# A graph layer and slice attention on one core: the self-loop product moves into the main pass

## What was changed

The self-loop product leaves the preparing stage. The main pass loads x and the three bf16 parts of each tile's rows (`hrow`), adds the parts back while it transposes them (three bf16 products with an identity into one PSUM tile), copies, multiplies by `slT`, and adds x. The self-loop bias is put into a row of `slT`, with that row subtracted from the others, since the last column of a table row is held at 1. `base` is gone. Edge lists are handled 238 chunks at once, in 7 turns with one raw buffer. The split rows (`parts`) have two buffers, x has three, and a semaphore now counts turns where it counted tiles. The subtraction of the last weight row moves from GpSimd to VectorE. The output bias is loaded ahead of the 42 slice tiles in the token stage, where it was loaded in the output pass behind them.

```diff
-    base = nc.dram_tensor("base", (NP, D), F32, kind="Internal").ap()
...
-    XR = 2
+            temp, table, starts, ident, ones, acc, srcs, keys, w_sb, start_row, flag, bfull, wxs, slT):
+
+    XR = 3
     x_t = sb(scope, "p_x", [P, XR, TPT, D])
     hn = sb(scope, "p_hn", [P, 2, TPT, D])
     rest = sb(scope, "p_rest", [P, TPT, D - 1])
-    parts = sb(scope, "p_parts", [P, TPT, TW], BF16)
-    xb = sb(scope, "p_xb", [P, TPT, D])
-    own = sb(scope, "p_own", [P, 2, TPT, D])
-    hT = sb(scope, "p_hT", [P, 2, DH, P])
+    parts = sb(scope, "p_parts", [P, 2, TPT, TW], BF16)
...
+    raw = sb(scope, "p_raw", [MC, 4, 2, P], I32)
+    rows = sb(scope, "p_rows", [MC, 2, 4, 2, P])
     key = sb(scope, "p_key", [MC, 2, 2, P])
-    junk = sb(scope, "p_junk", [MC, P])
+    place = sb(scope, "p_place", [MC, 2, P])
+    junk = sb(scope, "p_junk", [MC, 2, P])
...
-            def add_x(i, k):
-
-                pool.wait_ge(own_copied, i * TPT + k + 1)
-                pool.wait_ge(xb_ok, i * TPT + k + 1)
-                nc.gpsimd.tensor_tensor(own[:, i % 2, k, :], own[:, i % 2, k, :], xb[:, k, :], ALU.add).then_inc(own_ok, 1)
-
-            for i in range(TURNS):
-                for k in range(TPT):
-                    if i:
-                        add_x(i - 1, k)
-
-                        pool.wait_ge(own_ok, (i - 1) * TPT + k + 1)
-                    if k == 0:
-                        pool.wait_ge(x_in[i % XR], (i // XR + 1) * 16)
-                    nc.gpsimd.tensor_tensor(xb[:, k, :], x_t[:, i % XR, k, :], slb[:, :], ALU.add).then_inc(xb_ok, 1)
-                if i == TURNS // 2:
-
-                    pool.wait_ge(rel_in, 16 * (DH + 1))
-                    pool.wait_ge(ones_col, 2)
-                    for h in range(DH):
-                        nc.gpsimd.tensor_tensor(w_sb[:, h, :, 0:D], w_sb[:, h, :, 0:D], w_last[:, :, :], ALU.subtract).then_inc(rel_ok, 1)
-                if i == 0:
-                    nc.gpsimd.memset(acc[:, :, :], 0.0).then_inc(acc_ok, 1)
-            for k in range(TPT):
-                add_x(TURNS - 1, k)
+            nc.gpsimd.memset(acc[:, :, :], 0.0).then_inc(acc_ok, 1)
...
+                start = rows[:, b, 0, :, 0:1]
+                nc.vector.tensor_tensor(place[:, :, :], rows[:, b, 0, :, :], start.to_broadcast((MC, 2, P)), ALU.subtract).then_inc(loc_ok, 1)
+                nc.vector.tensor_tensor(junk[:, :, :], rows[:, b, 0, :, :], rows[:, b, 3, :, :], ALU.subtract).then_inc(order_ok, 1)
+                nc.vector.tensor_copy(ends[:, 1, 2 * e:2 * e + 2], rows[:, b, 0, :, 0])
+                nc.vector.tensor_copy(ends[:, 2, 2 * e:2 * e + 2], rows[:, b, 0, :, P - 1]).then_inc(ends_ok, 1)
                 dve.wait_ge(loc_ok, e + 1)
-                nc.vector.scalar_tensor_tensor(out=key[:, b, 0, :], in0=rows[:, b, 1, :], scalar=float(LOC), in1=key[:, b, 1, :],
+                nc.vector.scalar_tensor_tensor(out=key[:, b, :, :], in0=rows[:, b, 1, :, :], scalar=float(LOC), in1=place[:, :, :],
                                                op0=ALU.mult, op1=ALU.add).then_inc(key_ok, 1)
+                dve.wait_ge(order_ok, e + 1)
+                nc.vector.tensor_reduce(ends[:, 0, 2 * e:2 * e + 2], junk[:, :, :], AX_X, ALU.max).then_inc(ends_ok, 1)
...
+                    e = nc.vector.bn_stats(stats[:, k, :], x_t[:, i % XR, k, :])
+                e.then_inc(stats_ok, 1)
+                if i == 1:
+                    own_weights()
+                if i < EDGE_TURNS:
+                    edge_turn(i)
+                dve.wait_ge(stats_ok, i + 1)
                 for k in range(TPT):
-                    dve.wait_ge(stats_ok, i * TPT + k + 1)
-                    nc.vector.bn_aggr(mv[:, k, :], stats[:, k, :]).then_inc(mv_ok, 1)
-                dve.wait_ge(mv_ok, (i + 1) * TPT)
+                    e = nc.vector.bn_aggr(mv[:, k, :], stats[:, k, :])
+                e.then_inc(mv_ok, 1)
+                dve.wait_ge(mv_ok, i + 1)
                 nc.vector.tensor_scalar(var[:, :], mv[:, :, 1], EPS, None, ALU.add).then_inc(var_ok, 1)
-                if i < EDGE_TURNS:
-                    edge_turn(2 * i)
                 if i:
                     remainder(i - 1)
+                if i == EDGE_TURNS:
+                    judge()
+                    temperature()
+                if FOLD_AT <= i < FOLD_AT + DH:
+                    h = i - FOLD_AT
+                    if h == 0:
+                        dve.wait_ge(rel_in, 16 * (DH + 1))
+                        dve.wait_ge(ones_col, 2)
+                    nc.vector.tensor_tensor(w_sb[:, h, :, 0:D], w_sb[:, h, :, 0:D], w_last[:, :, :], ALU.subtract).then_inc(rel_ok, 1)
                 dve.wait_ge(std_ok, i + 1)
                 nc.vector.reciprocal(rstd[:, :], std[:, :]).then_inc(rstd_ok, 1)
                 dve.wait_ge(rstd_ok, i + 1)
                 if i >= 2:
 
                     dve.wait_ge(rest_ok, i - 1)
-                    dve.wait_ge(hT_ps, (i - 1) * TPT)
+                    dve.wait_ge(hi_ok, i - 1)
                 for k in range(TPT):
-                    nc.vector.tensor_scalar(hn[:, i % 2, k, :], x_t[:, i % XR, k, :], mv[:, k, 0:1], rstd[:, k:k + 1],
-                                            ALU.subtract, ALU.mult).then_inc(hn_ok, 1)
+                    e = nc.vector.tensor_scalar(hn[:, i % 2, k, :], x_t[:, i % XR, k, :], mv[:, k, 0:1], rstd[:, k:k + 1],
+                                                ALU.subtract, ALU.mult)
+                e.then_inc(hn_ok, 1)
...
+            convert(0)
+            deviation(0)
             for i in range(TURNS):
+                if i + 1 < EDGE_TURNS:
+                    convert(i + 1)
+                highest(i)
+                if i + 1 < TURNS:
+                    deviation(i + 1)
+                middle(i)
                 if i < EDGE_TURNS:
-                    convert(2 * i)
-                    convert(2 * i + 1)
-                if i:
-                    highest(i - 1)
-                act.wait_ge(var_ok, i + 1)
-                if i:
-
-                    act.wait_ge(rstd_ok, i)
-                nc.scalar.activation(std[:, :], var[:, :], ACT.Sqrt).then_inc(std_ok, 1)
-                if i:
-                    middle(i - 1)
-                for k in range(TPT):
-                    n = i * TPT + k
-                    act.wait_ge(hT_ps, n + 1)
-                    if n >= 2:
-
-                        act.wait_ge(own_ps, n - 1)
-                    nc.scalar.activation(hT[:, n % 2, :, :], p_hT[:, n % 2, 0:D].rearrange("p (h n) -> p h n", h=DH), ACT.Copy).then_inc(hT_ok, 1)
-                    if k:
-                        copy_own(i, k - 1)
-                    if i < EDGE_TURNS and k == 3:
-                        columns(2 * i)
-                copy_own(i, TPT - 1)
-                if i < EDGE_TURNS:
-                    columns(2 * i + 1)
-            highest(TURNS - 1)
-            middle(TURNS - 1)
+                    columns(i)
...
-            def own_product(i, k):
-                n = i * TPT + k
-                pe.wait_ge(hT_ok, n + 1)
-                if n >= 2:
-
-                    pe.wait_ge(own_copied, n - 1)
-                for h in range(DH):
-                    last = nc.tensor.matmul(p_own[:, n % 2, 0:D], hT[:, n % 2, h, :], slT[:, h, :], start=(h == 0), stop=(h == DH - 1))
-                last.then_inc(own_ps, 1)
...
-                    for h in range(DH):
-                        t = nc.tensor.transpose(p_hT[:, n % 2, h * P:(h + 1) * P], hn[:, i % 2, k, h * P:(h + 1) * P], ident[:, :])
-                    t.then_inc(hT_ps, 1)
-                    if k:
-                        own_product(i, k - 1)
...
+    hrow = sb(scope, "s_hrow", [P, TPT, TW], BF16)
+    hT = sb(scope, "s_hT", [P, DH, P])
+    ident_bf = sb(scope, "s_ident_bf", [P, P], BF16)
...
+    S_HT, S_HTC, S_OWN, S_OWNADD = 10 - CPT, 11 - CPT, 13 - CPT, 14 - CPT
...
-    def load_base(sp, i, k):
+    def load_own(sp, i, k):
         t = i * TPT + k
         behind(sp, xs_ok, t - TPT + 1)
-        sp.dma_start(bs[:, k, :], base[bass.ds(t * P, P), :]).then_inc(bs_in[k], 16)
+        sp.dma_start(bs[:, k, :], x[bass.ds(t * P, P), :]).then_inc(bs_in[k], 16)
+        sp.dma_start(hrow[:, k, :], table[bass.ds(t * P, P), :]).then_inc(bs_in[k], 16)
...
+        if n == S_OWNADD:
+            dve.wait_ge(own_ps, t + 1)
+            nc.vector.tensor_tensor(bs[:, k, :], p_x[:, 0:D], bs[:, k, :], ALU.add).then_inc(own_ok, 1)
...
+    def copy_hT(act, t):
+        act.wait_ge(hT_ps, t + 1)
+        behind(act, own_ps, t)
+        nc.scalar.activation(hT[:, :, :], p_x[:, 0:D].rearrange("p (h n) -> p h n", h=DH), ACT.Copy).then_inc(hT_ok, 1)
...
+        if n == S_HT:
+            pe.wait_ge(bs_in[k], i * 32 + 32)
+
+            behind(pe, xT_ok, t if general else t - 1)
+            behind(pe, own_ok, t)
+            for h in range(DH):
+                for a in range(PARTS):
```

(148 more changed lines are left out.)

133 lines of the change are left out of this document (51 added, 82 removed).

## The program it belongs to

```python
h = _layernorm(x)
hW = jnp.einsum('nd,rde->rne', h, weight)                 # 8 relations
m = segment_sum(hW[edge_type, src], dst)                  # messages
x = x + (h @ sl_w.T + sl_b + m / deg)                     # the self-loop product is h @ sl_w.T
xn = _layernorm(x)
slice_weights = softmax((xn @ W_x + b_x) @ W_slice / temp)        # 8 heads, 64 slices
slice_token = einsum(xn @ W_fx + b_fx, slice_weights) / (slice_weights.sum() + 1e-05)
out_slice = attention(slice_token)                        # 64 tokens a head
x = x + einsum(out_slice, slice_weights) @ W_out + b_out
```

## Baseline

| what | value |
|---|---|
| time, median of 3 runs | 2721.43 us (2718.57 to 2722.17) |
| the profiled execution's own time, and its span | 2727.91 us, 2726.2 us |
| first gather issued; last table store issued | 311.20 us; 300.84 us |
| busy in 1000:1500 us: PE, DVE, ACT, POOL | 422.86, 311.89, 190.37, 381.80 us |
| granted TensorE clock: 100:150, 300:320, 1000:1500, 2520:2550 us | 0.77, 0.50, 0.97, 0.50 of full speed |
| DMA share and rate: 100:150, 1000:1500 us | 0.76, 276 GB/s; 0.61, 178 GB/s |
| whole span busy: PE, DVE, ACT, POOL | 81%, 58%, 35%, 69% |

### Profiler output for the unedited kernel

The page is one execution under the profiler, slowest core; times in us unless marked ns, Lnnn a source line. Parts: engine busy times, 40 slices in busy tenths (PEclk is TensorE's granted clock), DMA queues, the critical chain, the costliest instruction groups (busy, mean ns, idle before and its releaser), DMA issues. The chain is left out here.

```text
span 2726.2 us, 57612 instructions
## 1 busy us (share of the span) xinstructions
PE 2219.8 (81%) x16516; PEld 1786.5 (66%) x16516; DVE 1581.9 (58%) x3924; ACT 944.0 (35%) x2536; POOL 1883.0 (69%) x1994
## 2 busy tenths in 40 slices
PE   3567478888888888988888888888888888886899
PEld 2445366677666666766666676766767766664688
DVE  6685346656666665666666565666666665653222
ACT  3543213333334333333334343333434333333000
POOL 6565577777777777777777777777777777770450
PEclk9876679999999999999999999999999999997799
DMA  3743456666666666666666666666666666662992
GB/s 116 271 166 152 141 155 176 176 178 177 177 178 178 178 185 176 178 176 180 176 177 181 177 186 177 178 177 181 180 179 188 180 181 174 177 174 84 350 298 76
DMA packets 184107, 488.32 MB, mean 179 GB/s; under 512 B 36965, under 2 KB 72813, under 8 KB 181967
## 3 DMA queue, kind: packets, MB, share of 16 engines
q0 software_dynamic: 106624, 327.66, 42.8%
q1 hardware_dynamic: 63023, 143.64, 14.6%
q10 hardware_dynamic: 14112, 12.85, 1.4%
HBM read 400.51 MB, written 83.50 MB: 178 GB/s over the span
## 5 line engine op out<-in xcount | busy, mean ns | idle before, releaser
L1151 POOL DMA_INDIRECT a_rows<-table,a_idx x1666 | 1632.9, 980 | 509.0 <-issue 356.7
L1235 DVE TENSOR_TENSOR acc<-acc,ap_chunk 128x256 f32 x1666 | 694.5, 417 | 692.1 <-PE ap_chunk L1296 629.3
L1296 PE MATMUL ap_chunk<-a_spot,a_rows 128*128 128x128 bf16 x9996 | 767.6, 224 | 342.3 <-DMA a_rows<-table,a_idx 173.3
L1296 PEld LDWEIGHTS ap_chunk<-a_spot,a_rows 128*128 128x128 bf16 x9996 | 634.1, 100 | 503.0 <-DVE acc L1235 192.2
L1311 PE MATMUL ap_acc<-w_sb,acc 128*128 128x257 f32 x3136 | 822.5, 407 | 0.7 <-DVE s_sx L776 0.7
L1311 PEld LDWEIGHTS ap_acc<-w_sb,acc 128*128 128x128 f32 x3136 | 601.6, 202 | 80.7 <-issue 0.9
L841 ACT ACTIVATE s_ex<-s_lg,s_least 128x64 f32<-128x64 f32 x784 | 261.3, 334 | 721.7 <-DVE s_least L804 721.7
L1215 DVE TENSOR_TENSOR a_spot<-a_count,keys 128x512 bf16<-128x512 bf16 (+1 forms) x392 | 281.1, 718 | 1.0 <-issue 1.0
L834 ACT ACTIVATE s_xT<-sp_x 128x256 f32<-128x256 f32 x98 | 37.6, 383 | 528.1 <-PE sp_x L868 521.8
L1176 ACT ACTIVATE acc<-acc 128x2048 f32<-128x2048 f32 x98 | 185.9, 1897 | 66.4 <-DVE s_deg L768 66.4
L884 PEld LDWEIGHTS sp_tok<-s_xn,s_sw 128*128 128x128 f32 x784 | 150.8, 193 | 65.6 <-issue 47.0
(11 more groups left out here) (152 smaller groups left out, 1585.6 us busy)
## 6 DMA issues: line engine op xcount, KB each, us to landing
mid<-s_sx SPq DMA_DIRECT2D x98, 384.0 KB
o_sl<-mid SPq DMA_DIRECT2D x98, 384.0 KB, 5.3
a_rows<-table,a_idx POOLq DMA_INDIRECT x1666
table<-p_parts SPq DMA_DIRECT2D x14, 1344.0 KB, 6.0
p_x<-in_x SPq DMA_DIRECT2D x14, 896.0 KB
base<-p_own SPq DMA_DIRECT2D x14, 896.0 KB, 7.8
s_bs<-base SPq DMA_DIRECT2D x98, 128.0 KB
out<-o_ot ACTq DMA_DIRECT2D x98, 128.0 KB, 3.8
```

What stands on the lines that cost most here:

```text
L1151: pool.indirect_dma_start(out=rows[:, c, :], out_offset=None, in_=table, in_offset=bass.IndirectOffsetOnAxis(ap=idx[:, k, c:c + 1], axis=0 ...
L1235: nc.vector.tensor_tensor(a, a, p_chunk[:, c % BANKS, 0:D].rearrange("p (a l) -> p a l", l=LOC), ALU.add).then_inc(added, 1)
L1296: e = nc.tensor.matmul(p_chunk[:, c % BANKS, h * P:(h + 1) * P], rows[:, c, n * D + h * P:n * D + (h + 1) * P], spot[:, c, :], start=(n == ...
```

## A guess before measuring

The prediction took VectorE and its exchanges to pace the preparing stage and GpSimd's gathers the main pass. It summed 2721 - 89 (preparing stage) + 17 (main pass) - 7 (output bias) = 2642 us, range 2612 to 2680.

## Measured

New time over old: 0.9524, so faster.

The kernel after takes 2591.24 us (median of 4 runs, 2589.3 to 2593.31) against 2721.28 us: a ratio of 0.9524, 95% interval 0.9507 to 0.954. That is 130 us less, 5%. The forecast was 2642 us with a range from 2612: the side is right, the size falls short by 51 us.

The account below looks back on a forecast made before the run.

Parts of the forecast that it names:

- The chain's removal: Preparing stage: transposes, own products, copies and GpSimd adds leave, VectorE's own work remains; first gather at about 222 us instead of 311.
- the forecast of 89 us less for this stage: Preparing stage up to the first gather: about 222 us instead of 311, so 89 us less.
- The size of a turn: Preparing stage: a turn of some 11.5 us without edges and 13.5 us with them, 175 us for 14.
- judging, weights and folding: Preparing stage: 17 us for this work, added to the 175 us for 14 turns.
- my 12, 13.5 and 15: Preparing stage: 12 us of start, 13.5 us for a turn with edges, 15 us of last split and store.
- Small operations fall once GpSimd is quiet: VectorE in the preparing stage: small operations such as the 1,249 ns subtraction of 128 columns fall to about 0.3 us.
- The main pass, +17 us forecast: Main pass: GpSimd sets the pace, most of TensorE's added 125 us hides; the pitch is allowed 0.8%, 17 us.
- The output bias, -7 us forecast: Start of the output pass: loading the bias earlier ends a 9.27 us wait, about 7 us of it comes back.
- The rival: Main pass: TensorE becomes the pace and the 125 us add fully, 2750 us; chance of slower 0.05.

## Review

### Why the prediction was right in its side and wrong in its size

**The main cause.** Of the 130 us, 121 lie before the first gather (311.2 to 190.0 us). That stage was held by two loops side by side: the self-loop chain of seven tiles in ScalarE's order, and the wait of the split rows for the store of their single buffer. Beneath them lay a third thing, GpSimd additions that stretch VectorE's operations once nothing else paces GpSimd. No single one explains the gain. With only the chain taken out of the kernel before, it took 2719.4 us against 2724.4. With the second split buffer as well it took 2675.2 us, and the first gather went from 306.1 to 262.7 us. From the other end: the finished kernel with its second split buffer taken away took 2639.6 us (first gather at 240.2), and with 14 GpSimd additions a turn put back that nobody waits for 2635.6 us (first gather at 232.5). So at the first gather the second buffer is worth 43 to 50 us once the chain is gone, and the absence of the additions 42.5 us once both loops are.

**What the rest is made of.** Between the kernel without the chain but with two buffers (262.7 us) and the finished one with additions put back (232.5 us) lie 30.2 us, read from the two traces and not from a run of their own: the first table store is issued at 39.4 instead of 58.0 us (18.6), the six turns after it take 90.1 instead of 103.5 us (13.4), the seven after those take 4 us more, and the end of the stage 2 us less. In the first, VectorE's first statistics start at 5.48 instead of 14.16 us, since they no longer wait for the self-loop weights, and GpSimd's memset of the ring, which held VectorE until it ended, starts at 7.53 instead of 17.38 us. The second falls in the turns with edge lists, which now go 238 chunks at once, in which x has a third buffer and ScalarE a new order, `base` is not stored, and GpSimd no longer subtracts the last weight row. How the 13.4 us divide among these was not tried, and in another order of steps each share could be another. But the kernel before shows what the last can cost: seven normalisings, 2.35 us in most of its turns, took 12.01 us beside that subtraction.

```profile
154.44 12.01 DVE L465 TENSOR_SCALAR p_hn<-p_x,p_mv,p_rstd 128x256 f32<-128x256 f32 x7
155.64 8.38 POOL L358 TENSOR_TENSOR w_sb<-w_sb,p_w_last 128x2048 f32<-128x2048 f32 x2
```

**The chain's removal, which the prediction took for the gain.** It said that transposes, products, copies and additions leave the stage and VectorE's own work is left. The end state was right: VectorE is now the pace. The reason was incomplete: the wait of the split rows for their store is named nowhere in it, since in the profile before it was 7.9 us in 14 turns. With transposes, products and copies gone and one buffer left, that wait was 98.8 us, and the first gather came only 5.1 us earlier. A wait that a longer one hides reads as small. That the forecast of 89 us less for this stage was reached at all is in part luck: the change also brought the second buffer, to which the prediction gave no term.

**The size of a turn, the term of the sum that failed.** I put 11.5 us for a turn without edges, 13.5 with them, and 17 us for judging, weights and folding on top: 222 us to the first gather (the terms add up to 175 + 17 + 12 + 15 = 219, so 3 us of the miss are a slip in the sum). Measured were 10.0 us without (VectorE's statistics began at 143.44 and 153.48 us, a folding step included), 11.9 with edges (table stores at 36.80 and 107.91 us, six turns), and 71.7 us for the last seven stores, with nearly all of the judging, weights and folding in them, where seven times 11.5 plus 17 makes 97.5. The first store and the end after the last one took 36.8 and 10.4 us, 7 more than my 12, 13.5 and 15 for them. The term was -89 us and measured -121; alone it takes the time 32 us below the forecast.

**Small operations fall once GpSimd is quiet.** I wanted the subtraction of 128 columns, 1249 ns in the mean before, to fall to 0.3 us. That mean was misread. By line (shortest, median and longest in ns) the kernel before has:

```profile
L378 DVE TENSOR_SCALAR p_key<-p_rows x14: 271/286/12343, 17.5 to 142.7; 119x128 f32<-119x128 f32 x14
L452 DVE TENSOR_SCALAR p_var<-p_mv x14: 170/292/12623, 17.2 to 271.8; 128x7 f32<-128x7 f32 x14
```

One instruction of each stood behind the memset of the ring, and the median subtraction took 286 ns already. The memset is in the kernel after too and holds other instructions there. The additions did little to VectorE in the kernel before, where GpSimd itself waited 96.8 us for the chain's results: the median normalising took 406 ns, as after, and of the 12.5 us by which all of them shrank some 9.7 lie in the one turn beside the weight row. Where nothing paces GpSimd the effect is large: put back into the kernel after, the additions raised the mean normalising from 407 to 646 ns and the operation on the seven variances from 171 to 453 ns.

**The main pass, +17 us forecast.** Wrong in size and sign, and the second step that failed: it measured -12. The claim that GpSimd's gathers set the pace was right, and the 1.6 us per tile on TensorE (1.3 forecast) hid fully: with the product left out the gathers took 2131.7 us, with it 2127.0. Three kernels with the product in the main pass took 2125.9 to 2127.0 us from first to last gather, four with the old main pass 2132.1 to 2141.3. Why the fuller one is the faster is not settled. With the product left out of it, the granted clock in 1000:1500 us was 0.95 instead of 0.98, a relation matmul took 412 ns instead of 392, and GpSimd waited 40.5 us instead of 26.5 for TensorE; a cost of the product that this outweighs would not show.

**The output bias, -7 us forecast.** Measured -0.7. The chain that ended last in the kernel before shows 9.27 us for the load of the bias, and I took this for a wait of TensorE. But that is the time of the load: beside it TensorE made the products of the first four tiles in 8.79 us, and stood idle for 1.91 us. Timeline of 2548:2563 us of the kernel before (start and length, then the idle time before it; x10 are those up to 2563):

```profile
2550.20 8.79 PE L1507 MATMUL op_o<-mix,o_sl 128*128 128x256 f32 x32 [1.79 <-PEq L1370]
2560.90 2.40 PE L1507 MATMUL op_o<-mix,o_sl 128*128 128x256 f32 x10 [1.91 <-DVE o_ot L1525]
```

So at most 1.9 us could come back, and TensorE's clock took some 1.2 of them. Windows of the kernel before (length, busy us of PE, PEld, DVE, ACT, POOL, then the granted clock, DMA share, GB/s):

```profile
2550.00:2555.00 5.00, 4.80 (x15) 4.00 (x16) 0.00 (x0) 0.00 (x0) 0.00 (x0) 0.65 1.03 398
2555.00:2560.00 5.00, 3.99 (x19) 3.17 (x17) 0.00 (x0) 0.00 (x0) 0.51 (x1) 1.00 0.49 186
```

and of the kernel after:

```profile
2416.00:2422.00 6.00, 5.67 (x13) 4.56 (x14) 0.42 (x1) 0.00 (x0) 5.61 (x9) 0.50 1.03 401
2422.00:2591.00 169.00, 166.83 (x772) 146.50 (x770) 41.18 (x97) 0.00 (x0) 62.95 (x90) 1.00 0.64 211
```

Before, the clock rose from 1.2 to 2.4 GHz within the first 5 us of the pass, and the other 752 products took 162.56 us at full clock. After, the first 6 us went at the 1.2 GHz level, and all 784 took 172.51 us, so the first 32 some 9.95 us instead of 8.79. In both kernels the token stage before the pass had run at the 1.2 GHz level. The page "TensorE: Matmul & The Clock Gate" of the Trainium skill, in the part on the clock gate, has TensorE at 1.2 GHz after idling and at 2.4 GHz once it is kept busy; the trace agrees with these levels.

**The rival**, that TensorE becomes the pace of the main pass (2750 us), did not come about: its wait for gathers fell from 31.7 to 3.9 us in 500, so this room is nearly used up.

### What to carry to other kernels

When a stage's turn is set by a loop through several engines, look for the next loop beneath it before pricing the removal of the first: add up the durations of each closed round (buffer, store, landing, reuse), for its wait is hidden while the longer loop runs. Here a turn took 19.0 us with both loops and 20.6 us in the round read with the chain gone; the first gather moved by 5.1 us with the chain out and by 48.5 with the second buffer too. GpSimd work beside VectorE can count as VectorE work, whoever reads its result. And look at the median beside a mean: one long instruction of 14 made 286 ns look like 1249.

### What the runs showed of the hardware

A GpSimd instruction stops some VectorE instructions entirely. In the kernel after, one memset of the ring does it alone:

```profile
7.53 12.26 POOL L328 MEMSET acc<- 128x14592 f32 x1
...
11.67 0.41 DVE L350 TENSOR_TENSOR p_junk<-p_rows 119x256 f32<-119x256 f32 x1
12.00 7.81 DVE L351 COPY p_ends<-p_rows 119x2 f32<-119x2 f32 x1
...
20.17 0.17 DVE L429 TENSOR_SCALAR p_var<-p_mv 128x7 f32<-128x7 f32 x1
```

A copy of two columns, 0.16 us in later turns, ended only when the memset did, and the instructions queued behind it with it, while the two subtractions just before it ran at their usual 0.41 us beside the same memset. Against additions the normalising of one tile went at GpSimd's rhythm: in the kernel before with the chain taken out, 5.17 us for seven, 0.74 us for each, where an addition of GpSimd took 0.72 to 0.77. The page "SBUF — State Buffer" of the Trainium skill, section on the two sides of SBUF, says why: VectorE and GpSimd share one port pair as an exclusive lock, which a VectorE operation needs in a two-port mode or with two SBUF inputs, the latter only against GpSimd operations that read SBUF. The traces agree, if the normalising and the copy ran in the two-port mode, which no row here shows: these two were held, the statistics, with one input, were not (404 to 409 ns in every kernel), and the two-input subtraction passed the memset, which reads nothing, but was lengthened by additions (2019 to 2247 ns).

The second surprise is the output pass: a load that stands with 9.27 us in the chain that ended last had cost TensorE 1.91 us of idle time, and its removal gave back 0.7 us, since TensorE then spent 1.2 us more on the same 32 products at its lower clock.
